# Second-stage edge rows gathered early through memory, edge products shared between two engines, two sums laid out anew

## The diff under test

The y rows are computed in a loop of their own at the start of the attention. Once they are in memory, GpSimd gathers the rows of the first 41 of 58 batches (8 tiles each) while the attention runs, into a buffer that lives on, and stores each batch to memory in the order of the edges. The second edge stage loads the rows from there with linear DMAs; GpSimd gathers the remaining 17 batches in its first rounds, and computes one of the products of two tiles in 5 of 8 pairs. The layout of the sums changes, and with it the matrix products of a tile (7 for 6) and the turning in the node stage (4 transposes of 128x128 for 16 products of 64x64). The first edge stage sums into three banks instead of two; another product moves to a shared bank. Several buffers of the attention share memory so that the new one fits, and the block matrix is cleared later, by VectorE.

```diff
+FAR = UN // 2
+EARLY = 41
+BATCHES = ST // FAR
+SHARED = (1,2,4,5,7,)
...
+        self.g_dram = nc.dram_tensor("g_rows", (P, ST, D), F32, kind="Internal").ap()
...
+def gather_far(c, pool, b, us):
+    for u in us:
+        j = b * FAR + u
+        if u == 0 and b >= 2:
+            pool.wait_ge(c.s_put[b % 2], b // 2 * 16)
+        c.nc.gpsimd.indirect_dma_start(
+            out=c.far[:, j % UN, :], out_offset=None, in_=c.y_dram,
+            in_offset=bass.IndirectOffsetOnAxis(ap=c.dst_all[:, j:j + 1], axis=0)).then_inc(c.s_far[b % 2], 16)
+
+def store_far(c, pool, b):
+    h = b % 2
+    pool.wait_ge(c.s_far[h], (b // 2 + 1) * FAR * 16)
+    pool.dma_start(c.g_dram[:, b * FAR:(b + 1) * FAR, :], c.far[:, h * FAR:(h + 1) * FAR, :]).then_inc(c.s_put[h], 16)
...
# first_edges
+        sum_bank = [(0, 1, 5)[u % 3] for u in range(UN - 1)] + [1]
+        back = [next(k for k in range(1, UN) if sum_bank[u - k] == sum_bank[u]) for u in range(UN)]
...
-                wait(pe, s_acc, j)
+                wait(pe, s_acc, j + 2 - back[u])
...
-                mm(bank[5][:, 0:2 * P], w2[:, :], h1[:, k % GR, :], start=True, stop=True).then_inc(s_l2, 1)
+                mm(bank[4][:, P:3 * P], w2[:, :], h1[:, k % GR, :], start=True, stop=True).then_inc(s_l2, 1)
...
# mix, GpSimd
-            nc.gpsimd.memset(bd[:, :, :, :], 0.0).then_inc(s_zero, 1)
+            for u in range(3):
+                pool.wait_ge(s_yd[u], 16 * ((NT + 2 - u) // 3))
+            for b in range(EARLY):
+                gather_far(c, pool, b, range(FAR))
+                if b:
+                    store_far(c, pool, b - 1)
...
# mix, VectorE
             turned(0)
-            for t in range(STEPS):
+            for t in range(NT):
                 if t + 1 < NT:
                     turned(t + 1)
+                rows_out(t)
+            for t in range(STEPS):
                 if t < NT:
                     biased(t)
...
+            dve.wait_ge(s_mq, NQ)
+            v.memset(bd_all, 0.0).then_inc(s_bz, 1)
...
# second_edges, GpSimd
-            gather_rows(c, pool, c.y_dram, [g[:, u, :] for u in range(UN)], s_prod, 2, s_got)
+            for i in range(ROUNDS):
+                b = EARLY + i
+                for p in range(UN // 2):
+                    if b < BATCHES:
+                        gather_far(c, pool, b, range(p, p + 1))
+                    if p == 3 and b <= BATCHES:
+                        store_far(c, pool, b - 1)
+                    if p in SHARED:
+                        q, u = i * (UN // 2) + p, 2 * p
+                        pool.wait_ge(s_wl[u // GM], i * 16 + 16)
+                        pool.wait_ge(s_gl[u // GM], i * 16 + 16)
+                        if q >= 4:
+                            pool.wait_ge(s_agg, 2 * q - 6)
+                        own(nc.gpsimd, u).then_inc(s_shared, 1)
...
# second_edges, SyncE, beside the load of the weights
+                    sp.wait_ge(c.s_put[k // 2], i * 16 + 16)
+                    sp.dma_start(g[:, k * GM:(k + 1) * GM, :], c.g_dram[:, bass.ds(i * UN + u, GM), :]).then_inc(s_gl[k], 16)
...
# second_edges, VectorE
-                for t in range(2):
-                    r = v.tensor_tensor(to[:, t, 1:7, :].rearrange("p (b d) f -> p b d f", b=2),
-                                        bcast(w[:, u + t, 1:3, :].unsqueeze(2), [P, 2, 3, MUL]),
-                                        bcast(g[:, u + t, MUL:].rearrange("p (d f) -> p d f", d=3).unsqueeze(1),
-                                              [P, 2, 3, MUL]), ALU.mult)
-                r.then_inc(s_prod, 1)
+                if u // 2 not in SHARED:
+                    own(v, u)
+                v.tensor_tensor(to[:, :, 1:4, :], bcast(w[:, two, 1:2, :], [P, 2, 3, MUL]),
+                                g[:, two, MUL:].rearrange("p t (d f) -> p t d f", d=3), ALU.mult).then_inc(s_prod, 1)
...
# second_nodes
-                    for k in range(4):
-                        for side in range(2):
-                            at = slice(side * MB, (side + 1) * MB)
-                            r = nc.tensor.matmul(bank[2 * (t % 2) + h][at, k * MB:(k + 1) * MB],
-                                                 acc[at, 2 * t + h, k * MUL:(k + 1) * MUL], c.ident[at, at],
-                                                 start=True, stop=True)
+                    for k in range(2):
+                        r = nc.tensor.transpose(bank[2 * (t % 2) + h][:, k * P:(k + 1) * P],
+                                                acc[:, 2 * t + h, k * P:(k + 1) * P], c.ident[:, :])
```

More of the change, by code:

```diff
@@ L133, in __init__ @@
         self.s_got = [self.sem(f"s_got{u}") for u in range(UN)]
+        self.s_far = [self.sem(f"s_far{h}") for h in range(2)]
+        self.s_put = [self.sem(f"s_put{h}") for h in range(2)]
         self.rec_dram = nc.dram_tensor("rec_sorted", (P * ST, RF), F32, kind="Internal").ap()
@@ L643, in layer2 @@
                 wait(act, s_wt, g_ - GR + 1)
-                nc.scalar.activation(h2[:, k % GR, :], bank[5][:, 0:2 * P], ACT.Silu,
+                nc.scalar.activation(h2[:, k % GR, :], bank[4][:, P:3 * P], ACT.Silu,
                                      scale=float(MUL) ** -0.5).then_inc(s_h2, 1)
@@ L711, in add @@
                 dve.wait_ge(s_acc, j + 1)
-                v.tensor_tensor(flat(acc, b), flat(acc, b), bank[u % 2][:, 0:P + 1], ALU.add).then_inc(s_acc, 1)
+                v.tensor_tensor(flat(acc, b), flat(acc, b), bank[sum_bank[u]][:, 0:P + 1], ALU.add).then_inc(s_acc, 1)
             def tile(i, u, last):
@@ L733, in turn @@
                 wait(pe, s_h1, g_)
+                wait(pe, s_h2, g_)
                 nc.tensor.transpose(bank[4][0:GM * NB, 0:P], attr[:, k % GR, :], c.ident[:, :]).then_inc(s_tp, 1)
@@ L762, in sums @@
                     pe.wait_ge(s_oh, i * (UN // OG) + u // OG + 1)
-                wait(pe, s_acc, j)
+                wait(pe, s_acc, j + 2 - back[u])
                 for side in range(2):
                     at = slice(side * MB, (side + 1) * MB)
-                    r = mm(bank[u % 2][at, 0:P + 1], oh[:, u % (2 * OG), :], g[:, u, side * P:(side + 1) * P + 1],
+                    r = mm(bank[sum_bank[u]][at, 0:P + 1], oh[:, u % (2 * OG), :], g[:, u, side * P:(side + 1) * P + 1],
                            start=True, stop=True)
@@ L1360, in sb @@
             return c.sb(name, shape, dt, ctx)
-        wy = sb("wy", [P, 2, 2 * P])
         wqkv = sb("wqkv", [P, 2, 3 * D])
@@ L1372, in mix @@
         nil = sb("mx_nil", [1, 512], BF16)
-        zr = sb("mx_zr", [NP_, 3, D])
-        zt_all = sb("mx_zt", [P, 2 * 2 * 4 * NP_])
-        yr = sb("mx_yr", [NP_, 3, 2, P])
+        zt_all = sb("mx_zt", [P, 16 * QC + 2 * (NS + 2) * P])
         kv_all = sb("mx_kv", [P, 5 * 2 * D])
@@ L1381, in mix @@
         qt = sb("mx_qt", [P, 2, N])
-        qsq = sb("mx_qsq", [P, 2, 4 * NP_])
-        qn = sb("mx_qn", [P, 2, 4 * NP_])
+        qsq_all = sb("mx_qsq", [P, 2 * 4 * NP_])
         work = sb("mx_work", [P, 2, (NS + 1) * QC])
-        shf = sb("mx_shf", [P, 2, 8, QC])
-        bd = sb("mx_bd", [P, 2, NS + 2, P])
         svec = sb("mx_svec", [P, 2])
@@ L1393, in mix @@
         ke = ke_all[0:NP_, :].rearrange("p (r h f) -> p r h f", r=4, h=H0)
-        zt = zt_all[:, :].rearrange("p (r k n) -> p r k n", r=2, k=2)
-        mt = zt_all[:, 0:2 * (NS + 2) * HC].rearrange("p (k f) -> p k f", k=2)
+        zt = zt_all[:, 0:2 * N].rearrange("p (k n) -> p k n", k=2)
+        qn = zt_all[:, 2 * N:2 * N + 8 * NP_].rearrange("p (r n) -> p r n", r=2)
+        shf = zt_all[:, 0:16 * QC].rearrange("p (r s n) -> p r s n", r=2, s=8)
+        bd_all = zt_all[:, 16 * QC:16 * QC + 2 * (NS + 2) * P]
+        bd = bd_all.rearrange("p (k s e) -> p k s e", k=2, s=NS + 2)
+        mt = ke_all[:, 2 * (NS + 2) * HC:4 * (NS + 2) * HC].rearrange("p (k f) -> p k f", k=2)
+        zr = kv_all[0:NP_, 0:3 * D].rearrange("p (u f) -> p u f", u=3)
+        wy = work[:, 0, 0:4 * P].rearrange("p (k f) -> p k f", k=2)
+        qsq = qsq_all[:, :].rearrange("p (r n) -> p r n", r=2)
+        yr = qsq_all[0:NP_, 0:3 * D].rearrange("p (u k f) -> p u k f", u=3, k=2)
         mtt = ke_all[:, 0:2 * (NS + 2) * HC].rearrange("p (k f) -> p k f", k=2)
@@ L1408, in mix @@
         s_y = c.sem("mx_s_y")
+        s_sc = c.sem("mx_s_sc")
+        s_bz = c.sem("mx_s_bz")
         s_yd = [c.sem(f"mx_s_yd{u}") for u in range(3)]
@@ L1449, in mix @@
         STEPS = NT + 4
-        K, KB, BT, BY, BKV, BQ, BS = bank[0:2], bank[2], bank[3], bank[4], bank[5], bank[6], bank[7]
+        K, KB, BKV, BQ, BS = bank[0:2], bank[2], bank[5], bank[6], bank[7]
         def q_cols(j):
@@ L1473, in _ @@
             last.then_inc(s_zero, 1)
-            pool.wait_ge(s_zero, 3)
-            nc.gpsimd.memset(bd[:, :, :, :], 0.0).then_inc(s_zero, 1)
+            for u in range(3):
[4 more added lines that the diff above has]
+                    store_far(c, pool, b - 1)
         @block.sync
@@ L1505, in put @@
```

(119 more changed lines are left out.)

## The program it belongs to

```python
# first edge stage
XF = xn @ filters;  out = segment_sum(edge_weight[:, None] * XF[dst], src)
# second edge stage: y = (xs @ w1_s, xv @ w1_v), rows of all nodes
h = silu(silu(edge_attr @ fc_w1) @ fc_w2);  wA, wB, wC, wD = split(h @ fc_w3, 4)
es, ev = ys[dst], yv[dst]
m0a = wA * es * sh0
m0b = wD * einsum('eud,ed->eu', ev, sh1)
m1a = wB[:, :, None] * es[:, :, None] * sh1[:, None, :]
m1b = wC[:, :, None] * ev * sh0[:, :, None]
ns = segment_sum(concat(m0a, m0b), src) * dn;  nv = segment_sum(concat(m1a, m1b), src) * dn
os_ = ns @ w2_s + sc_s;  ov = einsum('nud,uv->nvd', nv, w2_v) + sc_v
# attention: normalised q, k, products of pairs of features, linear in the nodes
```

## The kernel as it stood

| | before |
|---|---|
| time, median of 3 | 3211.34 us (3209.56 to 3218.41) |
| profiled execution | 3219.77 us, span 3218.0 us |
| PE / DVE / ACT / POOL busy | 2096.5 / 1798.3 / 1037.3 / 1492.3 us |
| indirect gathers of the second edge stage, x464 | 473.3 us busy |
| indirect gathers of the first edge stage, x464 | 441.8 us busy |

### One profiled run, no edit

How to read it: one execution, slowest core, us unless ns; L and a number is a source line. 1 busy time by engine, 2 the same in 40 slices (tenths; PEclk the granted TensorE clock), 3 DMA queues, 4 the chain that set the end, 5 groups by cost and what they waited for, 6 DMA issues and landing times. The chain is left out here.

```text
span 3218.0 us, 56258 instructions
## 1 busy us (share of the span) xinstructions
PE 2096.5 (65%) x15275; PEld 1506.2 (47%) x15275; DVE 1798.3 (56%) x3851; ACT 1037.3 (32%) x3259; POOL 1492.3 (46%) x1511
## 2 busy tenths in 40 slices
PE   5430000089898887896688599866666665936997
PEld 1330000044444443765434288755555555934665
DVE  7610000145555554595598788788888885275332
ACT  1000000055455554251344200065555553211333
POOL 0877777576667775000000000177777774002554
PEclk8555555588889998897899799999999998558999
DMA  3100000155556667000011344476666665042333
GB/s 139 45 6 7 6 7 6 53 176 188 191 191 197 202 205 170 8 0 19 28 34 33 74 106 107 112 229 197 199 199 198 197 196 97 1 140 83 58 55 48
DMA packets 168665, 338.55 MB, mean 105 GB/s; under 512 B 40824, under 2 KB 103531, under 8 KB 168040
## 3 DMA queue, kind: packets, MB, share of 16 engines
q1 hardware_dynamic: 99944, 197.35, 19.3%
q0 software_dynamic: 68608, 139.81, 17.8%
HBM read 244.06 MB, written 92.96 MB: 105 GB/s over the span
## 5 line engine op out<-in xcount | busy, mean ns | idle before, releaser
L543 POOL DMA_INDIRECT e_g<-y_rows,dst_all x464 | 473.3, 1020 | 657.4 <-POOLq L1356 513.9
L543 POOL DMA_INDIRECT g<-z_rows,dst_all x464 | 441.8, 952 | 187.9 <-issue 132.1
L306 POOL DMA_INDIRECT rec_sorted<-rec_in,row x416 | 419.6, 1009 | 201.6 <-issue 130.6
L1960 ACT ACTIVATE e_ohs<-e_oh,rec 128x64 f32<-128x64 f32 x1392 | 358.9, 335 | 273.4 <-PE bank L2034 134.2
L2027 PE MATMUL bank<-e_prod,e_oh 128*64 128x256 f32 x928 | 280.6, 418 | 251.4 <-DVE e_prod L1991 250.4
L734 PE MATMUL bank<-ident,e_attr 128*32 128x128 f32 x116 | 35.0, 301 | 461.9 <-DVE e_w L684 452.0
L712 DVE TENSOR_TENSOR acc<-acc,bank 128x129 f32 x464 | 134.5, 290 | 295.6 <-PE bank L766 226.2
L766 PE MATMUL bank<-g,oh 128*64 128x129 f32 x1856 | 216.1, 318 | 64.2 <-DVE acc L712 49.7
L680 DVE TENSOR_TENSOR x<-x,z 125x6400 f32<-125x6400 f32 x1 | 6.8, 6825 | 430.9 <-PEq L171 430.9
L649 ACT ACTIVATE g<-g,rec 128x256 f32<-128x256 f32 x464 | 233.7, 504 | 32.0 <-DMA g<-z_rows,dst_all 28.8
L734 PEld LDWEIGHTS bank<-ident,e_attr 128*32 128x32 f32 x116 | 11.1, 96 | 488.2 <-DVE e_w L684 452.7
(11 more groups left out here) (422 smaller groups left out, 4633.7 us busy)
## 6 DMA issues: line engine op xcount, KB each, us to landing
w_rows<-e_wout SPq DMA_DIRECT2D x116, 512.0 KB
e_w<-w_rows SPq DMA_DIRECT2D x116, 512.0 KB
mx_shf<-q_rows SPq DMA_DIRECT2D x192, 125.0 KB, 3.2
ex_w<-in_L_ffn_W SPq DMA_DIRECT2D x16, 512.0 KB, 10.0
rec<-rec_sorted SPq DMA_DIRECT2D x2, 3712.0 KB, 12.3
g<-z_rows,dst_all POOLq DMA_INDIRECT x464
e_g<-y_rows,dst_all POOLq DMA_INDIRECT x464
rec_sorted<-rec_in,row POOLq DMA_INDIRECT x416, 2.1
```

What stands on the lines that cost most here:

```text
L306: nc.gpsimd.indirect_dma_start(out=c.rec_dram, out_offset=bass.IndirectOffsetOnAxis(ap=row[0:n, t:t + 1], axis=0), in_=rec_in[0:n, t, :], ...
L543: nc.gpsimd.indirect_dma_start(out=slots[j % UN], out_offset=None, in_=table, in_offset=bass.IndirectOffsetOnAxis(ap=c.dst_all[:, j:j + 1] ...
L1960: r = nc.scalar.activation(ohs[:, u % 4, d, :], oh[:, u % (2 * OG), :], ACT.Copy, scale=flat(rec, j)[:, R_SH + 1 + d:R_SH + 2 + d])
```

## Timing with the edit

Change in run time: +3.8%.

The changed kernel takes 3336.99 us (3331.75 to 3345.31, 4 runs) against 3214.88 us before: 1.0375 times as long, 95% interval 1.0333 to 1.0417. The profiled execution has a span of 3330.0 us against 3218.0.

| part of the span, us | before | after |
|---|---|---|
| attention, until TensorE's last projection | 518.5 (1560.5 to 2079.0) | 543 (1558.0 to 2100.9) |
| until the second edge stage begins | 2 | 192 (2100.9 to 2293.1) |
| second edge stage | 633 (2080.8 to 2713.6) | 586 (2293.1 to 2878.7) |
| node stage | 102 (to 2815.3) | 48 (to 2927.1) |

The account below looks back on a forecast made before the run. The prediction took GpSimd's gathers to set the second edge stage's pace, VectorE next. Its terms, -80-30-30+30+4+20 = -86 us, gave about 3125 us, range 3045 to 3205.

Parts of the forecast that it names:

- DMA crowding in the query loop: Attention's query loop: gathers and stores oversubscribe the DMA engines, already 0.46 busy; +20 us.
- The attention's other work: Attention: y rows' own loop 40 us for 25 tiles, 10 given back by VectorE's loop; clearing the block matrix +4.
- Second edge stage: Second edge stage: a pair of tiles falls from 2.65 to 2.3 us; 232 pairs save 80 us.
- First edge stage: First edge stage: gathers wait 39.8 us of 550 for the sums; a third bank takes most of that, -30 us.
- Node stage: Node stage, TensorE wholly busy at 1.2 GHz: four whole transposes for sixteen quarter products save an estimated 30 us.
- The strongest way to the other side: Second edge stage: GpSimd products of 2.5 us, plus 60 us crowded DMA in the attention; +33, 3244 us; slower given 0.11.

## Review

### Why the prediction was wrong

**The main cause.** The prediction was 3125 us, faster by 86; measured were 3337, slower by 122. GpSimd cannot gather 41 batches in the time that the attention gives it. It needed 672 us from the moment the y rows were in memory, while the other engines were done 487 us after it; 192 us of the span pass with TensorE, VectorE and ScalarE idle. Of the 672 us 197.5 are waits for stores: each batch's store was issued after the eight gathers of the next, and the very next gather reuses the buffer half that the store reads, so every batch from the third on paid the landing of 1 MB nearly in full, 5.1 us. With only the store moved between the fourth and fifth gather these waits fell to 41 us and the time by 132, to 3205 us. With the early batches cut to 36 as well, GpSimd ended ahead of the others and the kernel took 3169 us, 49 faster than before. So the 192 us are shown to be GpSimd's own chain, and the waits for stores its largest avoidable part.

**The step that failed** is the one that was not there. The sum priced the early gathers in the attention only by what they do to the others, 20 us for the DMA engines, and never added up GpSimd's own time against the time it was given. The rows allowed it: 328 gathers at the 1.32 us that the prediction quotes are 433 us, and the diff makes every batch from the third on wait for a store of 1 MB, at the 200 GB/s of the edge stages 5 us, 39 times: about 200 us. That estimate is 633 us, against 487 that there were and 518.5 that the whole attention took before: an overrun of well over 100 us, before anything slows it.

**The terms that were priced** come near their sum, but by errors that cancel: -80 for the second edge stage, -30 each for the first edge stage and the node stage, +34 and +20 for the attention make -86; measured were -47, nothing, -53 and +24.5, about -76, with the gap of 192 us left out.

**DMA crowding in the query loop, forecast +20: 1 us.** The query loop's products run from 1841.0 to 2074.3 us before and from 1862.7 to 2096.9 after, 233 and 234 us, with the DMA engines 0.89 busy instead of 0.48.

**The attention's other work, forecast +34 (30 for a loop of its own over the y rows, 4 for clearing the block matrix): +24.5, the 1 us included.** 518.5 us became 543. The first loop over the y rows ran about as priced: its larger normalisation took 0.634 us a tile, the smaller 0.430 and the copy 0.383, 1.45 us, and all rows were in memory 53 us after GpSimd had finished its constants.

**Second edge stage, forecast -80: -47.** The prediction let a pair of tiles fall from 2.65 to 2.3 us all through, with VectorE about 1.9 us busy, because the gathers leave and five of eight pairs share a product with GpSimd. Without gathers that is what came: 2.31 us a pair, VectorE 1.92 of them busy. But while 17 rounds still gather it takes 2.54: 136 pairs at 0.24 us more are the 33 us that are missing. That the remaining gathers cost nothing is the step that failed here. What holds the gathering rounds at 2.54 us (the DMA engines 0.89 busy, TensorE's clock 0.92 instead of 1.00, or gathers on GpSimd between the products) is open. Sharing is worth less than what VectorE is spared: with the store moved and all products back on VectorE, a pair without gathers took 0.14 us longer, not the 0.34 that 0.55 us in five pairs of eight make.

**First edge stage, forecast -30 for a third bank: nothing.** The gathers take 613 us before and after. GpSimd's wait for the sums stays (39.8 us before, 41.7 after, in 550 us), and TensorE's wait for VectorE's additions only falls from 47.1 to 40.7 us. The prediction took the wait of GpSimd for the cost of too few banks; which step of that chain does limit the stage was not tried.

**Node stage, forecast -30 for four whole transposes in place of sixteen quarter products: -53.** The estimate by instructions was too low, and the clock, which it took as given, changed as well: before, TensorE was granted 0.50, the lower of its two levels (1.2 GHz), for the whole middle of the stage, though TensorE was busy all through; after, 0.82 on average, 0.50 until 2895 us and 1.00 from 2905 us on. The same products with the output weights, 422 ns before, took 292 ns. How much of the 53 us is the clock and how much the fewer instructions was not tried.

**Chances and range.** The strongest way to the other side was named as slow products on GpSimd in the second edge stage, with 60 us for crowded DMA engines in the attention: 3244 us. A product on GpSimd took 1.06 to 1.09 us, not the 2.5 supposed there, GpSimd waited for TensorE in that stage, and the crowding cost 1 us. That the engine was right is luck; neither mechanism was the one that worked, and the measured 3337 us lie beyond both the range (3045 to 3205) and that case.

### What to carry to other kernels

Work moved onto an idle engine is not free because the engine is idle: add up its own chain, waits included, and compare it with the time until the next stage's barrier. A double buffer that is filled, then stored, then at once refilled overlaps nothing: look in the diff for the instruction that frees a buffer and how late it is issued. And where moved work can be cut in size, the right amount is what ends with the others: with the store moved, 36 batches instead of 41 turned 59 us in which the others waited for GpSimd into 14 us in which it waited for them.

### What the runs showed of the hardware

A gather issued by GpSimd takes 0.95 us alone and up to 1.97 us when it meets one of VectorE's 1.2 us products of the attention, both inputs of which lie in SBUF (the on-chip memory that holds the tiles). Sorted by what VectorE ran for most of a gather's first 0.95 us, the 75 gathers of the changed kernel beside these products took 1.61 us on average, the 50 beside VectorE's reciprocals, which read one tile, 0.98. Over the whole it is 363.6 us busy for 328 gathers, where 328 times 0.95 would be 312; with VectorE idle, from 2110 us on, gathers are back at 0.95. The price depends on the product: in the second edge stage of the kernel before, beside VectorE's products of 0.55 us and less, also from SBUF, a gather took 1.02 us. The Trainium skill, "SBUF — State Buffer", section "Who interferes with whom", says that a VectorE instruction with two SBUF inputs contends with a GpSimd instruction that reads SBUF; the trace agrees, 1.61 against 0.95 us. The same section reports of a probe that products of two tensors did not stall a DMA; the indirect gather reads its row numbers from SBUF, and here the instruction that issues it does take longer beside such products, so for it the measurement decides.

The delay runs the other way too. With five products in eight pairs on GpSimd, and the store moved, 16 of VectorE's 232 products of 128x256 in the second edge stage took over 0.6 us, the longest 1.93; with none on GpSimd all took at most 0.43 (the median is 0.42 both times).

The DMA engines stood at a share of 0.89 in the query loop of the changed kernel and at 1.04 with the store moved, against 0.48 before, and the loop took about 1 us more of 233 both times.
